# Moving the value projection behind the first scores, its bias to the residual rows, and dropping two matmuls on zeros, in an eight-core attention and mixture-of-experts block

## The chip, the cores and the metric

One Trainium2 chip, all 8 of its NeuronCores (two dies of four). Every core runs the same program on its own 512 of the 4 x 1024 tokens. The metric is the device time in microseconds of the slowest core.

## The reference, cut to what matters

```python
x = x + attn(layernorm(x))          # 16 heads of 8, 1024 keys, D = 128
x = x + ffn(layernorm(x))           # 2 shared experts, 8 routed, top 2, hidden 512
# in attn:
xn = layernorm_with_eps(x) * ln_g + ln_b
q, k, v = xn @ Wq + bq, xn @ Wk + bk, xn @ Wv + bv      # heads (16) x 8
w = softmax(q . k / sqrt(8)) over the keys
y = sum over keys of w * v
```

The weights w of one query and head sum to one, so a constant added to every row of v comes out as the same constant added to y.

## The kernel before, in words

A core first normalises all 1024 tokens of its batch (xn), turns them (xnT) and projects q for its own 512 tokens and k and v for all 1024. q and k are held as three bf16 parts each, and the six products of parts that matter are stacked along the contraction ("stacks"), so that one bf16 matmul gives a score of nearly float32. ScalarE writes part 0 and part 1 (L592 to L607), VectorE the remainders and part 2 (`remainder`, `part2`, L739 to L758); `parts_ready` counts the finished ones: q, k's first half, k's second half. For the first two pairs of heads TensorE gathers the stacks itself: `build(n)` (three matmuls on a matrix that picks rows), copied out by ScalarE (`keep_build`, L609). Builds 0 to 2 belong to pair 0, builds 3 to 5 to pair 1. The stacks of the other pairs go through DRAM.

Then there are 64 steps. `scores(n)` (L1084) writes 128 queries x 1024 keys for two heads into one of two PSUM slots; VectorE reduces it to maxima (`maxima`, L764, TENSOR_REDUCE of line 770). After four such steps (one unit) GpSimd joins the halves and splits the maxima in two bf16 rows (`split_max`, L507), and SyncE sends those rows by four small DMAs into the stacks (`send_rows`, L375), so that `shifted(s)` (L1102) gives the scores with their maxima subtracted. ScalarE takes exp, and `weigh(i)` (L1119) multiplies by v (`vst`), from step 6 on. TensorE's order is written out by hand: ten `scores` ahead (LEAD = 10), with builds 3 to 5 behind scores 0 to 2 and two matmuls on zeros (`keep_warm`) behind each of scores 3 to 9; then each step issues `scores(s+10)`, `shifted(s)` and `weigh`. Before the first build there are two more matmuls on zeros (WARM_STACKS).

GpSimd works through one list: memsets, the picks, the padding of `vst`, six pieces of weight splitting (`split_w`, W_BEFORE = 6; each expert takes four, lines 498 to 504), then `split_max(0)`, two pieces, `split_max(1)` and so on. VectorE's list at the start is: remainder 0, 1, part2 0, remainder 2, part2 1, take_v 0, part2 2, take_v 1, and then the maxima. `x_res` holds the residual rows; attention is added to them on VectorE in `norms2` (L801), after about 110 us. In PSUM the v projections use banks 5 and 6, which are later two of the three banks of `ring`; build 5 uses bank 5.

Of the kernel before, what the change touches and what calls it, by code (L numbers as in the profile page):

```python
# [24 lines left out]
ALU = mybir.AluOpType  # L25
# [3 lines left out]
P = 128  # L29
# [72 lines left out]
BUILD_BEHIND = (0, 1, 2)  # L102

DVE_TILES = (3, 2)
TWO_ONES = struct.unpack("f", struct.pack("I", 0x3F803F80))[0]
# [7 lines left out]

WARM_FIRST, WARM_STACKS, WARM_MAXIMA, WARM_STEP = 16, 2, 2, 1

# [58 lines left out]
def transformer_block(nc, x, consts, picks, w1, w2, out):  # L174
    with ExitStack() as ctx:
# [99 lines left out]

        q_place, k_places, v_places = bank[2], (bank[3], bank[4]), (bank[5], bank[6])
        build_places = (o_ps, bank[3], bank[4], o_ps, bank[4], bank[5])
# [32 lines left out]
        parts_ready = sem("parts_ready")  # L310
        v_ready = sem("v_ready")
        q_out = sem("q_out")
        k_out = sem("k_out")
# [149 lines left out]
        def _(pool):  # L463
# [60 lines left out]

            pool.wait_ge(consts_in, 16)
            for n in range(W_BEFORE):
                split_w(n)
# [38 lines left out]
        def _(act):  # L566
# [67 lines left out]

            A(loaded[:, 1:2], zeros[:, 0:1], ACT.Exp)
            for s in range(STEPS * UNITS):
                u, d = divmod(s, STEPS)
                for a in range(2):
                    m = 2 * s + a

                    if u >= PROBS_RING and a == 0:
                        act.wait_ge(pv_done, TILES * ((u - PROBS_RING) // 2) + 2 * (d + 1))
                    held(A(probs[:, u % PROBS_RING, 2 * d + a, :], ring[m % 3][:, :], ACT.Exp, scale=SCALE), s2_full, m + 1  # L643
                         ).then_inc(exp_done, 1)
                    if a == 0 and s >= COPY_O_BEHIND and (s - COPY_O_BEHIND) % (2 * STEPS) == 0:
                        copy_o((s - COPY_O_BEHIND) // (2 * STEPS))
# [25 lines left out]
        def _(dve):  # L672
# [74 lines left out]

            def take_v(i):
                shape = [P, TILES // 2, H, DH]
                held(V.tensor_tensor(vst[:, 4 * i:4 * i + 4, :, 0:DH], v_places[i].rearrange("p (t h d) -> p t h d", h=H, d=DH),  # L750
                                     matrix("bv").rearrange("p (h d) -> p h d", d=DH).unsqueeze(1).to_broadcast(shape),
                                     ALU.add), v_full, i + 1).then_inc(v_ready, 1)

            remainder(0)
# [3 lines left out]
            part2(1)  # L758
            take_v(0)
            part2(2)  # L760
            take_v(1)


# [25 lines left out]
            def norms2(g, part):  # L789
# [6 lines left out]
                if part == 0:  # L796
                    if g == 0:
                        dve.wait_ge(slot_read, STEPS * UNITS + 2)
                    else:
                        dve.wait_ge(norm_done, NORMALISED)  # L800
                    V.tensor_tensor(x_res[:, ts, :], x_res[:, ts, :], y_all[:, ts, :], ALU.add).then_inc(x1_done, 1)  # L801
                    return
# [229 lines left out]
        def _(pe):  # L1032
# [18 lines left out]
            for i in range(2):  # L1051
                held(mm(k_places[i], matrix("wk"), xnT[:, i * HALF:(i + 1) * HALF], start=True, stop=True), xnT_ready, i + 1
                     ).then_inc(qk_full, 1)
            for i in range(2):
                for t in range(4):
# [4 lines left out]
            def build(n):  # L1060
# [6 lines left out]
                if n == 3:  # L1067
                    pe.wait_ge(built, 1)
                elif n == 4:
                    pe.wait_ge(built, 3)  # L1070
                elif n == 5:
                    pe.wait_ge(v_ready, 1)
                for part in range(PARTS):
# [4 lines left out]

            keep_warm(WARM_STACKS, bank[1])
            for n in range(BUILDS):  # L1080
# [94 lines left out]
            for n in range(LEAD):  # L1175
                scores(n)

                if n in BUILD_BEHIND:
                    build(BUILDS + BUILD_BEHIND.index(n))
                elif n > BUILD_BEHIND[-1]:  # L1180
                    pe.wait_ge(built, BUILDS + 1)
# [137 lines left out]
```

## Time and profile before

| what | value |
|---|---|
| median of 3 runs | 191.1 us (191.0 to 191.29) |
| the profiled execution, its own time | 191.13 us |
| its span, core 4, the slowest | 189.6 us (cores 188.9 to 189.6) |
| TensorE / VectorE / ScalarE / GpSimd busy | 179.7 / 153.3 / 135.6 / 90.8 us |
| mean granted TensorE clock of core 4 | 0.841 |

A span runs from the first to the last instruction of a core; some 1.5 us lie around it. All times in the rows below are microseconds from the span's start. In a timeline a row is a run of instructions of one line: start, duration from first start to last end, engine, line, operation, output and input, count, and in brackets the idle time before it and what ended that. An instruction's start to the next one's start is often shorter than its duration, since the engines overlap the tail of one with the head of the next.

### The profile page before, as it was taken

Reading aid. Unit: us, or ns where it says so; the run is one execution under the profiler, and the core shown is the slowest. Engines: PE = TensorE matmul, PEld = TensorE weight load, DVE = VectorE, ACT = ScalarE, POOL = GpSimd, SP = SyncE. Lnnn points to the kernel's source line nnn. Section 1 sums busy time; section 2 is a strip of 40 time slices with the busy share of each in tenths; the row PEclk is TensorE's granted clock in tenths of the full one; section 3 lists DMA queues with packets and bytes.
Section 4 is the critical chain, followed back from the end, with each engine's and each line's share of the span. In section 5 each row is a group of like instructions: output and inputs, shape, how many; then the busy total and the mean of one; then the engine's idle time right before and its main releaser. Section 6 shows DMA issues by size and latency. Waiting matters only on the chain.

```text
span 189.6 us, 4326 instructions; the slowest of 8 cores (188.9 to 189.6 us)
## 1 busy us (share of the span) xinstructions
PE 179.7 (95%) x1426; PEld 102.2 (54%) x1426; DVE 153.3 (81%) x292; ACT 135.6 (72%) x288; POOL 90.8 (48%) x179
## 2 busy tenths in 40 slices
PE   6789998999999999999999999998999999999993
PEld 2254212333333333333334336878999988889992
DVE  1878999999998999999996724769969976496994
ACT  3167613988887888888887994865878796955960
POOL 7469877777667556666667500022223500053530
PEclk9998888888888888888888888888888888888999
DMA  4999702242222435220000000008000005200000
GB/s 97 245 304 350 271 4 64 63 115 64 64 63 66 114 73 146 36 84 0 4 2 4 0 3 2 0 2 225 0 0 3 3 3 148 73 0 3 0 28 28
DMA packets 18077, 13.07 MB, mean 69 GB/s; under 512 B 9896, under 2 KB 14088, under 8 KB 18056
## 3 DMA queue, kind: packets, MB, share of 16 engines
q1 hardware_dynamic: 18056, 12.80, 25.2%
q8 instruction: 11, 0.18, 0.4%
q14 instruction: 10, 0.08, 0.2%
HBM read 10.72 MB, written 2.05 MB: 67 GB/s over the span
## 4 chain that ended last, share of the span: by engine, by line
PE 80%; DVE 7%; DMA 4%; issue 3%; ACT 2%; SPq 1%; POOL 1%; POOLq 0%; DVEq 0%; ACTq 0%
PE o_ps L1128 22%; PE slot L1096 11%; PE ring L1112 10%; PE slot L1170 5%; PE slot L1173 5%; PE slot L1172 5%; PE ring L1219 5%; PE ring L1221 4%; PE ring L1222 4%; DMA x_res<-x 2%; DMA stacks<-mparts 2%; PE ring L1075 1%; DVE halfmax L770 1%; PE o_ps L1037 1%; PE slot L1136 1%
## 5 line engine op out<-in xcount | busy, mean ns | idle before, releaser
L643 ACT ACTIVATE probs<-ring 128x512 f32<-128x512 f32 x128 | 69.3, 596 | 16.9 <-PE ring L1112 16.3
L770 DVE TENSOR_REDUCE halfmax<-slot 128x2 f32<-128x1024 f32 x64 | 77.2, 1224 | 5.0 <-PE slot L1096 1.7
L1128 PE MATMUL o_ps<-probs,vst 128*32 128x256 f32 x512 | 46.2, 444 | 0.2 <-ACT o_all L623 0.2
L946 DVE TENSOR_TENSOR hid_low<-hid,hid_high 128x256 fp32r<-128x256 f32 (+1 forms) x68 | 37.1, 568 | 10.2 <-ACT hid_high L659 10.1
L654 ACT ACTIVATE hid<-slot,given 128x256 f32<-128x256 f32 (+1 forms) x68 | 32.4, 517 | 14.4 <-PE slot L1173 14.0
L1112 PE MATMUL ring<-stacks 64*128 64x256 bf16 x256 | 28.8, 302 | 0.7 <-DMA stacks<-mparts 0.7
L1096 PE MATMUL slot<-stacks 64*128 64x512 bf16 x128 | 28.0, 434 | 0.6 <-DVE halfmax L770 0.5
L517 POOL TENSOR_SCALAR negmax<-halfmax 128x1 f32<-128x1 f32 x64 | 17.6, 288 | 19.0 <-DVE halfmax L770 18.7
L549 POOL TENSOR_TENSOR acc<-acc,gated 128x256 f32<-128x256 f32 (+1 forms) x11 | 10.4, 941 | 29.2 <-DVE gated L969 29.2
L1219 PE MATMUL ring<-hid_high,w_high 128*128 128x256 f32 (+1 forms) x68 | 22.7, 333 | 1.2 <-DVE hid_low L946 1.2
L1096 PEld LDWEIGHTS slot<-stacks 64*128 64x128 bf16 x128 | 6.2, 93 | 31.8 <-issue 25.7
L659 ACT CAST hid_high<-hid 128x256 fp32r<-128x256 f32 (+1 forms) x55 | 23.3, 460 | 0.0
L1170 PE MATMUL slot<-rT_high,w_high 128*128 128x256 f32 (+1 forms) x68 | 22.8, 335 | 0.0
L1172 PE MATMUL slot<-rT_low,w_high 128*128 128x256 f32 (+1 forms) x68 | 22.0, 324 | 0.0
L1173 PE MATMUL slot<-rT_high,w_low 128*128 128x256 f32 (+1 forms) x68 | 22.0, 324 | 0.0
L1221 PE MATMUL ring<-hid_low,w_high 128*128 128x256 f32 (+1 forms) x68 | 21.9, 322 | 0.0
L1222 PE MATMUL ring<-hid_high,w_low 128*128 128x256 f32 (+1 forms) x68 | 21.9, 322 | 0.0
L1112 PEld LDWEIGHTS ring<-stacks 64*128 64x128 bf16 x256 | 15.7, 99 | 11.0 <-ACT probs L643 3.7
L1128 PEld LDWEIGHTS o_ps<-probs,vst 128*32 128x32 f32 x512 | 11.1, 113 | 16.0 <-ACT probs L643 10.2
L555 POOL TENSOR_SCALAR hid_high<-hid 128x256 fp32r<-128x256 f32 x13 | 6.3, 487 | 25.6 <-ACT hid L654 25.6
L1219 PEld LDWEIGHTS ring<-hid_high,w_high 128*128 128x128 f32 x68 | 14.4, 212 | 2.6 <-DVE hid_low L946 2.1
L1170 PEld LDWEIGHTS slot<-rT_high,w_high 128*128 128x128 f32 x68 | 14.7, 216 | 1.8 <-issue 1.2
(150 smaller groups left out, 230.2 us busy)
## 6 DMA issues: line engine op xcount, KB each, us to landing
w_raw<-w SPq DMA_DIRECT2D x20, 256.0 KB, 6.0
stacks<-scr SPq DMA_DIRECT2D x12, 144.0 KB
gate_in<-gates_scr SPq DMA_DIRECT2D x2, 640.0 KB, 5.7
stacks<-mparts SPq DMA_DIRECT2D x64, 0.5 KB, 2.2
picks_in<-picks SPq DMA_DIRECT2D x1, 768.0 KB, 8.5
gate_in<-gates_scr SPq DMA_DIRECT2D x2, 384.0 KB, 5.4
scr<-k_parts SPq DMA_DIRECT2D x1, 576.0 KB, 4.4
x_res<-x SPq DMA_DIRECT2D x2, 256.0 KB, 4.2
```

What stands on the lines that cost most here:

```text
L643: held(A(probs[:, u % PROBS_RING, 2 * d + a, :], ring[m % 3][:, :], ACT.Exp, scale=SCALE), s2_full, m + 1).then_inc(exp_done, 1)
L654: held(A(hid[:, n % 2, k, 0:size], up_ps[k][:, 0:size], ACT.Gelu, bias=column("b1", e * HCH + k)), up_full, HCH * n + k + 1).then_inc(gelu ...
L770: held(V.tensor_reduce(halfmax[:, u % MAX_RING, :, tile, of_keys], slots[n % SLOTS][:, :, :], AX.X, ALU.max, negate=True), s1_full, n + 1) ...
L946: ins = V.tensor_tensor(hid_low[:, n % 2, k, 0:size], hid[:, n % 2, k, 0:size], hid_high[:, n % 2, k, 0:size].bitcast(F32), ALU.subtract). ...
L1096: ins = mm(slots[n % SLOTS][:, a, :], qs[rows, p, g * QUERIES + tile:(g + 1) * QUERIES:GTILES], ks[rows, p, of_keys * HALF:(of_keys + 1) * ...
L1112: ins = mm(ring[m % 3][:, i * QUERIES:(i + 1) * QUERIES], ks[rows, p, c * P:(c + 1) * P], qs[rows, p, g * QUERIES:(g + 1) * QUERIES], star ...
L1128: last = mm(o_ps[VCOLS * h:VCOLS * (h + 1), 0:QUERIES], vst[:, c, head, :], probs[:, u % PROBS_RING, c // 2 * 2 + a, at], start=(c == 0), ...
L1170: ins = mm(up_ps[k][:, 0:size], high, rT_high[:, kind, cs], start=True, stop=False)
L1172: mm(up_ps[k][:, 0:size], high, rT_low[:, kind, cs], start=False, stop=False)
L1173: mm(up_ps[k][:, 0:size], low, rT_high[:, kind, cs], start=False, stop=True).then_inc(up_full, 1)
L1219: held(mm(result, high, hid_high[:, n % 2, k, 0:size], start=(k == 0), stop=False), low_done, HCH * n + k + 1)
L1221: mm(result, high, hid_low[:, n % 2, k, 0:size], start=False, stop=False)
```

## The change

- TensorE: the eight float32 matmuls on a half of the tokens that give v (there are two halves) no longer stand right behind the k projection. The first half stands behind scores 3, the second behind scores 5, each in the place of two matmuls on zeros. The second waits until build 5 has been copied out of bank 5.
- TensorE: the two matmuls on zeros ahead of the first build are gone, and build 5 no longer waits for v.
- v is taken out of PSUM by ScalarE, by two plain copies behind its load of the Exp table, where VectorE did it with the bias added.
- The bias of v is added to the core's own 512 residual rows by one GpSimd TENSOR_TENSOR (128 x 512 float32, in place in `x_res`), which stands ahead of the six pieces of weight splitting and waits for the first half of xn. VectorE's addition of attention to the residual rows waits for it.

```diff
+VALUES_BEHIND = (3, 5)
-WARM_FIRST, WARM_STACKS, WARM_MAXIMA, WARM_STEP = 16, 2, 2, 1
+WARM_FIRST, WARM_MAXIMA, WARM_STEP = 16, 2, 1
-        q_place, k_places, v_places = bank[2], (bank[3], bank[4]), (bank[5], bank[6])
+        q_place, k_places, v_places = bank[2], (bank[3], bank[4]), (bank[6], bank[5])
@@ gpsimd
             pool.wait_ge(consts_in, 16)
+            pool.wait_ge(xn_dve, 1)
+            pool.wait_ge(xn_act, 1)
+            G.tensor_tensor(x_res[:, 0:OWN, :], x_res[:, 0:OWN, :], matrix("bv").unsqueeze(1).to_broadcast([P, OWN, D]), ALU.add
+                            ).then_inc(bias_added, 1)
             for n in range(W_BEFORE):
                 split_w(n)
@@ scalar
             A(loaded[:, 1:2], zeros[:, 0:1], ACT.Exp)
+            for i in range(2):
+                held(nc.scalar.copy(vst[:, 4 * i:4 * i + 4, :, 0:DH], v_places[i].rearrange("p (t h d) -> p t h d", h=H, d=DH)),
+                     v_full, i + 1).then_inc(v_ready, 1)
@@ vector
             part2(1)
-            take_v(0)
             part2(2)
-            take_v(1)
@@ norms2
                         dve.wait_ge(slot_read, STEPS * UNITS + 2)
+                        dve.wait_ge(bias_added, 1)
@@ tensor
-            for i in range(2):
+            def values(i):
+                if i == 1:
+                    pe.wait_ge(built, BUILT * BUILDS)
                 for t in range(4):
                     at = (4 * i + t) * P
                     last = mm(v_places[i][:, t * P:(t + 1) * P], xnT[:, at:at + P], matrix("wv"), start=True, stop=True)
@@ build
-                elif n == 5:
-                    pe.wait_ge(v_ready, 1)
@@
-            keep_warm(WARM_STACKS, bank[1])
             for n in range(BUILDS):
                 build(n)
@@ the ten scores ahead
                 if n in BUILD_BEHIND:
                     build(BUILDS + BUILD_BEHIND.index(n))
+                elif n in VALUES_BEHIND:
+                    values(VALUES_BEHIND.index(n))
                 elif n > BUILD_BEHIND[-1]:
```

## Rows read from the trace of the kernel before

**Rows 1.** The page's part 4, core 4: shares of the chain that ended last.

```profile
PE 80%; DVE 7%; DMA 4%; issue 3%; ACT 2%; SPq 1%; POOL 1%; POOLq 0%; DVEq 0%; ACTq 0%
```

**Rows 2.** The chain in order of time, core 4: start, duration, what.

```profile
26.95 3.75 DMA stacks<-mparts
...
37.63 0.67 PE o_ps L1128 x8
```

**Rows 3.** Core 5: VectorE's timeline, and the chain at the first weigh.

```profile
18.62 21.98 DVE L770 TENSOR_REDUCE halfmax<-slot 128x2 f32<-128x1024 f32 x19 [0.91 <-PE slot L1096]
...
36.84 0.66 PE o_ps L1128 x8
```

**Rows 4.** TensorE's timeline, core 4.

```profile
1.88 6.08 PE L1037 MATMUL o_ps<-cold 128*128 128x512 bf16 x16 [1.88 <-DVE cold L675]
...
13.53 1.95 PE L1057 MATMUL ring<-given,xnT 128*128 128x128 f32 x16
...
17.55 0.95 PE L1075 MATMUL ring<-k_parts,pick 128*128 128x512 bf16 x3
18.43 0.44 PE L1096 MATMUL slot<-stacks 64*128 64x512 bf16 x2
...
22.23 0.44 PE L1096 MATMUL slot<-stacks 64*128 64x512 bf16 x2
...
23.23 0.44 PE L1096 MATMUL slot<-stacks 64*128 64x512 bf16 x2
```

**Rows 5.** VectorE's timeline, core 4.

```profile
15.52 0.69 DVE L746 TENSOR_TENSOR k_parts<-rest,k_parts 128x512 bf16<-128x512 f32 x1
...
16.72 0.69 DVE L746 TENSOR_TENSOR k_parts<-rest,k_parts 128x512 bf16<-128x512 f32 x1
...
18.91 12.94 DVE L770 TENSOR_REDUCE halfmax<-slot 128x2 f32<-128x1024 f32 x11 [0.91 <-PE slot L1096]
...
23.85 2.35 DVE L770 TENSOR_REDUCE halfmax<-slot 128x2 f32<-128x1024 f32 x2
24.98 2.35 DVE L770 TENSOR_REDUCE halfmax<-slot 128x2 f32<-128x1024 f32 x2
```

**Rows 6.** ScalarE's timeline, core 4.

```profile
15.64 0.62 ACT L600 CAST k_parts<-rest 128x512 bf16<-128x512 f32 x1 [0.41 <-DVE rest L741]
```

**Rows 7.** GpSimd's timeline, core 4.

```profile
15.55 1.13 POOL L498 TENSOR_SCALAR w_high<-w_raw 128x512 fp32r<-128x512 f32 x1
...
18.69 0.62 POOL L502 TENSOR_SCALAR w_high<-w_raw 128x512 fp32r<-128x512 f32 x1 [0.16 <-POOL w_low L500]
...
20.88 0.62 POOL L498 TENSOR_SCALAR w_high<-w_raw 128x512 fp32r<-128x512 f32 x1 [0.16 <-POOL w_low L504]
21.65 1.27 POOL L500 TENSOR_TENSOR w_low<-w_raw,w_high 128x512 fp32r<-128x512 f32 x1
22.90 0.58 POOL L517 TENSOR_SCALAR negmax<-halfmax 128x1 f32<-128x1 f32 x2
24.11 0.54 POOL L517 TENSOR_SCALAR negmax<-halfmax 128x1 f32<-128x1 f32 x2 [0.63 <-DVE halfmax L770]
24.81 0.20 POOL L521 TENSOR_SCALAR mparts<-negmax 128x4 bf16<-128x4 f32 x1 [0.16 <-POOL negmax L517]
```

**Rows 8.** Core 3: timelines of GpSimd, VectorE, TensorE, and the chain.

```profile
15.68 1.52 POOL L500 TENSOR_TENSOR w_low<-w_raw,w_high 128x512 fp32r<-128x512 f32 x1
...
16.60 1.16 DVE L746 TENSOR_TENSOR k_parts<-rest,k_parts 128x512 bf16<-128x512 f32 x1
...
17.90 0.95 PE L1075 MATMUL ring<-k_parts,pick 128*128 128x512 bf16 x3 [0.67 <-DVE k_parts L746]
...
27.26 3.29 DMA stacks<-mparts
```

**Rows 9.** Windows of core 4: PE, PEld, DVE, ACT, POOL busy, granted clock, DMA.

```profile
8.00:11.00 3.00, 1.15 (x9) 0.97 (x10) 2.54 (x9) 1.47 (x4) 0.00 (x0) 1.00 0.96 286
...
16.00:17.00 1.00, 1.00 (x5) 0.43 (x4) 1.00 (x3) 0.45 (x2) 0.85 (x2) 0.81 1.05 390
```

More of the change, by code:

```diff
@@ L311, in transformer_block @@
         v_ready = sem("v_ready")
+        bias_added = sem("bias_added")
         q_out = sem("q_out")
@@ L746, in part2 @@
                 held(V.tensor_tensor(at(2), rest[:, n, :], at(1), ALU.subtract), part1_done, n + 1).then_inc(parts_ready, 1)
[L748 to L752, printed above, removed]
             remainder(0)
```

## The prediction, made before the changed kernel was run

> **What bounds the kernel now.** I read the page's chain first: four fifths of the path that ends last is TensorE's [rows 1]. From the first `weigh` on TensorE hardly waits, so the question is only when it gets there. The chain in order of time says what sets that on core 4: the last of the four small DMAs that carry unit 0's maxima, issued at 26.95, lands 3.75 later at 30.70; `shifted(0)` follows at 30.84, and the first `weigh` starts at 37.63 [rows 2], 6.79 behind it. Whatever moves 37.63 moves the end.
>
> A second path runs beside that one. On core 5 the rows landed early, and the first `weigh` came at 36.84: there VectorE's maxima ran without a gap, 19 of them from 18.62 [rows 3]. So the maxima alone put the first `weigh` at their start plus 18.22. On core 4 they start at 18.91 [rows 5], which would give 37.13: this second path has 0.50 of slack. All the changed work lies ahead of 27 us, so I follow these two paths.
>
> **The change, part by part (core 4).**
>
> *The v projection leaves its place.* It held TensorE from 13.53 for 1.95 [rows 4], and with the two matmuls on zeros it stood ahead of build 0. What the first scores need is later, though: build 2 is the instruction ahead of `scores(0)` in TensorE's order, and starts at 17.55; `scores(0)` follows 0.88 later, at 18.43 [rows 4], and the first maximum 0.48 after that, at 18.91 [rows 5]. Build 2 needs part 2 of k's second half, VectorE's TENSOR_TENSOR at 16.72. That stands behind `take_v(0)`, whose input is ready at the end of ScalarE's cast, 15.64 + 0.62 = 16.26 [rows 6]. Without `take_v` it could start at 16.31 and be done at 17.00. That is the gain on offer: build 1 is freed too (its input, the op at 15.52, is done at 16.21 [rows 5], and ScalarE's copy of it is what `scores(0)` waits for), and `scores(0)` could move from 18.43 to about 18.10, by 0.33.
>
> *The bias on GpSimd takes that back.* The new TENSOR_TENSOR has no twin in the trace; the nearest row is the split's float32 TENSOR_TENSOR on 128 x 512, 1.27 when undisturbed [rows 7]. A bound below is the one-input form, 0.62; above, the slowest split of that kind with two inputs that I show, 1.52 [rows 8]. I take 1.27: same shape, same number of inputs. It starts where the first piece of splitting starts now, 15.55, and that piece took 1.13 where the same one later took 0.62 [rows 7]: it was held off 0.51 by VectorE's op of 15.52, which has two inputs in SBUF. So the bias runs until 15.55 + 0.51 + 1.27 = 17.33. What does VectorE do meanwhile? Core 3 shows it: GpSimd's TENSOR_TENSOR ran from 15.68 to 17.20, and VectorE's part 2, begun at 16.60, took 1.16 instead of 0.69; it ended 0.56 after GpSimd's, and build 2 started 0.14 after that, at 17.90 [rows 8]. On that core this was chance; in the changed kernel it is the rule, since the bias is under way on every core when part 2 becomes ready. It then ends at 17.33 + 0.56 = 17.89, build 2 starts at 18.03 instead of 17.55, and the first maximum comes 0.48 later, at 19.39. The bounds of the bias put this between −0.17 (0.62) and +0.73 (1.52).
>
> The Trainium skill has this as a rule, in GPSIMD Engine Reference, section Specifications: GpSimd's SBUF interfaces are shared with VectorE, and contend with VectorE's instructions that have two SBUF inputs. The rows of core 3 agree, with the 0.47 that part 2 lost. Without the rule or the row one would book the 0.33 as a gain.
>
> *The v projection behind scores 3 and 5.* A step of scores with two matmuls on zeros takes 23.23 − 22.23 = 1.00; one with the three of a build takes (22.23 − 18.43) / 3 = 1.27 [rows 4]. A matmul is thus 0.27, two are 0.54, and the scores 0.46. VectorE takes 24.98 − 23.85 = 1.13 for a maximum [rows 5]. The v projection took 1.95, less some 0.15 of tail, for both halves, at the full clock; its new place has a granted clock of 0.81 [rows 9]. Half of it is then 0.90 / 0.81 = 1.1, and the step 0.46 + 1.1 = 1.55. Counted from the start t of scores 3: the maximum 3 starts at t + 0.48, the next could at t + 1.61, but scores 4 only starts at t + 1.55, so it starts at t + 2.03; the one after at t + 3.16; scores 6 starts at t + 1.55 + 1.00 + 1.55 = t + 4.10, its maximum at t + 4.58, where without the projections it would be t + 0.48 + 3 x 1.13 = t + 3.87. VectorE runs dry twice, 0.7 in all. Bounds: at the full clock the step is some 1.3 and the loss 0.2; if each half simply cost 1.1 − 0.54 with no slack it is 1.1. I take 0.7.
>
> *Sum of the maxima's path:* +0.48 (start) + 0.7 (dry) − 0.5 (slack) = +0.7; first `weigh` at 38.3.
>
> *The rows' path.* The first piece of splitting follows the bias at about 17.2 and lets VectorE's waiting op go first, another 0.5. The six pieces take, undisturbed, 2.19 (18.69 to 20.88) twice and 2.02 (20.88 to 22.90) [rows 7]: 6.40 in all, so `split_max(0)` starts at 17.2 + 0.5 + 6.40 = 24.1 instead of 22.90. Its second part, at 24.11 now behind 0.63 of idle time, starts 0.57 behind the first, at 24.7; maximum 3, ending 0.48 later than now, asks for 24.59. So GpSimd ends last, and the maxima are split at 25.4 instead of 24.81, +0.6. The last small DMA is then issued at 27.5. Its landing is the unknown: 3.75 on core 4, 3.29 on core 3, whose DMA was issued 0.31 later and which landed at about the same time as core 4's [rows 2, 8]. With 3.29 the rows are there at 30.8 (+0.1), with 3.75 at 31.3 (+0.6). This path asks for a first `weigh` at 37.7 to 38.3, the maxima's for 38.3. Not all of a shift there reaches the end: core 5's 0.79 ahead of core 4 at the first `weigh` is 0.5 at the end (189.1 against 189.6). I take +0.6.
>
> *Costed at nothing:* ScalarE's two copies (it is idle from 24.5 until `shifted(0)`; without that cover 1.2), VectorE's wait for the bias (met 90 us earlier; nothing is queued behind it for long), the wait of the second half of v for build 5 (copied out at about 23.5, some 1 us ahead), the removed zeros (TensorE is not the last to be ready; at most 0.5 if it were). SyncE's queue gets nothing new; behind unit 0's rows stand the stacks of pair 2, due at 38.2, some 8 us later. GpSimd has idle time in every later unit (0.63 of 4 steps alone at 24.11) and catches up in unit 1.
>
> The slowest core's profiled time was 191.13, its span 189.6; the runs' median is 191.1, so I put the sum on that: 191.1 + 0.6 = 191.7.
>
> **Rivals.**
>
> 1. *Not slower: VectorE gets the port first, or TensorE's clock stays up.* If part 2 isn't held, the first maximum is at 18.58, the maxima's path gives 18.58 + 18.22 + 0.7 = 37.5, and the rows' path still has the bias on GpSimd: 15.55 + 0.51 + 1.27, then 6.40, about 0.05 later than now once the first pieces, no longer held off (0.51 + 0.43 now), are counted. That is 191.1 to 191.2. It decides if part 2 ends before 17.2. Against it: rows 8. The other half: the granted clock is 0.81 by 16 [rows 9], after more than 4 us of gapless projections. With less work there the fall may come later. At 1.00 until 26 us the three steps with builds shrink from 1.27 to VectorE's 1.13, and the dry time to 0.2: 0.48 − 0.42 + 0.2 − 0.5 is below zero, and the rows decide, +0.1 to +0.6. The Trainium skill, TensorE: Matmul & The Clock Gate, Part 1, calls this a peak-current limit that all-zero operands don't trip; by it the dropped zeros change nothing, but the moved projection may. Chance of either: 0.27, 191.2.
>
> 2. *TensorE falls to its lower level.* Between the k projection (ends 13.7) and build 2 TensorE now has 1.6 of work in 4.3. If it drops to 1.2 GHz, its matmuls run as the first sixteen did, 6.08 / 16 = 0.38 [rows 4], against 0.27 in the steps. Each of four steps grows by 0.12 x 4 = 0.5, less what hides: +1.5 on top, 193. For it: the gap is new. Against: between 8 and 11 TensorE was busy 1.15 of 3.0, and the granted clock stayed at 1.00 [rows 9]; the projections behind it ran at its full 2.4 GHz (four passes of 128 columns in 0.22). Chance 0.08.
>
> 3. *Faster.* The rows land quickly, as on core 5, 0.8 earlier, on the slowest core as well, and the port doesn't matter: then the maxima's path decides at 37.0 to 37.4, 190.7. Chance 0.10.
>
> **How the numbers follow.** Forecast 0.55. A run of this kernel can tell 0.2%, 0.38 us, from no change. The forecast's own spread (+0.2 to +1.1) lies mostly above 0.38: slower 0.50 from it and 0.07 from rival 2; same 0.05 and 0.21 from rival 1, with 0.02 more; faster 0.10 and 0.05 of rival 1's. The range drops most of rival 2 and the tail of rival 3: 190.8 to 192.6.
>
> **What would show it.** Right: part 2 of k's second half lasts 1.3 or more, and ends 0.56 behind the bias; build 2 at 18 and the first maximum at 19.1 to 19.4; VectorE idle behind maxima 3 and 5; `split_max(0)` at 24, without idle time ahead of its second part; first `weigh` near 38.2. Wrong: part 2 at 0.69, the first maximum ahead of 18.7, a granted clock of 1.00 beyond 16 us, or rows that land before 30.3.

## The result, and the profile after

The changed kernel took 179.96 us (median of 6 runs, 178.0 to 181.27), the kernel before beside it 191.19 (6 runs, 191.0 to 192.21): a ratio of 0.938, 95% interval 0.932 to 0.944. The forecast was 191.7, in a range of 190.8 to 192.6. It missed by 11.7 us, and on the wrong side.

One thing has to be said before any number below can be read. In a given run some cores carry a granted TensorE clock of 0.81 for nearly the whole kernel and others 1.00, always both cores of a pair (0-1, 2-3, 4-5, 6-7), and one such pair sets the slowest core. How many pairs it is differs from run to run and is here the effect itself, so the medians below are over all runs; only the ratios leave out runs in which one die lags.

The page of the changed kernel (core 7, the slowest); in the row PEclk each digit is the granted clock in a fortieth of the span:

```profile
span 177.6 us, 4316 instructions; the slowest of 8 cores (174.8 to 177.6 us)
...
PE 161.8 (91%) x1420; PEld 95.4 (54%) x1420; DVE 149.9 (84%) x290; ACT 135.5 (76%) x290; POOL 93.1 (52%) x180
...
PEclk9969999999999999999999999999999999999999
...
PE 52%; DVE 28%; issue 6%; DMA 5%; ACT 4%; SPq 2%; POOL 2%; POOLq 1%; DVEq 0%; ACTq 0%
...
L773 DVE TENSOR_REDUCE halfmax<-slot 128x2 f32<-128x1024 f32 x64 | 73.0, 1218 | 1.6 <-PE slot L1101 1.3
```

The chain was 80% TensorE [rows 1]; now it is 52%, and VectorE's maxima have come in. TensorE's busy time fell from 179.7 to 161.8 with 1420 matmuls recorded where there were 1426. The six that are missing are the matmuls on zeros that the change leaves out, some 1.6 by the prediction's 0.27 each. The rest is the same work at another clock. The stretches of the kernel before, core 4, and of the changed one, core 7 (busy time and count of TensorE, its weight loads, VectorE, ScalarE, GpSimd, then granted clock, DMA share, GB/s):

```profile
core 4: us, PE busy (x) PEld busy (x) DVE busy (x) ACT busy (x) POOL busy (x), PEclk, DMA share, GB/s
40.00:80.00 40.00, 39.55 (x432) 13.79 (x428) 37.29 (x32) 33.90 (x66) 25.74 (x61) 0.81 0.31 75
...
177.00:188.00 11.00, 9.22 (x73) 8.40 (x71) 9.30 (x21) 5.98 (x18) 2.63 (x4) 1.00 0.04 12
```

```profile
core 7: us, PE busy (x) PEld busy (x) DVE busy (x) ACT busy (x) POOL busy (x), PEclk, DMA share, GB/s
16.00:17.00 1.00, 0.00 (x0) 0.00 (x0) 1.00 (x2) 0.94 (x2) 1.00 (x3) 1.00 0.85 322
40.00:80.00 40.00, 38.88 (x488) 14.63 (x481) 39.78 (x36) 38.33 (x74) 29.41 (x70) 1.00 0.37 98
```

Between 40 and 80 us the changed kernel issues 488 matmuls where the one before issued 432, and VectorE takes 36 maxima in 39.78 busy us instead of 32 in 37.29: TensorE has stopped being the bound, and VectorE is. The window 16:17 answers to [rows 9], which had 0.81. In the kernel before the clock is back at 1.00 in the window 177 to 188, near the end. So the time did not come from the 20 us in which the diff works. It came from a clock that did not fall there, and then stayed up for the next 160 us.

The start itself, on core 0, VectorE, GpSimd and TensorE in three timelines:

```profile
15.25 2.02 DVE L757 TENSOR_TENSOR k_parts<-rest,k_parts 128x512 bf16<-128x512 f32 x2
18.59 9.27 DVE L773 TENSOR_REDUCE halfmax<-slot 128x2 f32<-128x1024 f32 x8 [1.32 <-PE slot L1101]
```

```profile
14.61 1.09 POOL L532 TENSOR_TENSOR x_res<-x_res,given 128x512 f32<-128x512 f32 x1
15.67 1.06 POOL L501 TENSOR_SCALAR w_high<-w_raw 128x512 fp32r<-128x512 f32 x1
```

```profile
17.41 0.81 PE L1081 MATMUL ring<-k_parts,pick 128*128 128x512 bf16 x3 [0.21 <-DVE k_parts L757]
...
21.38 0.39 PE L1101 MATMUL slot<-stacks 64*128 64x512 bf16 x2
21.70 1.16 PE L1065 MATMUL ring<-given,xnT 128*128 128x128 f32 x8
22.79 0.39 PE L1101 MATMUL slot<-stacks 64*128 64x512 bf16 x2
```

VectorE's two ops on k take 2.02 together, where the same two took 0.69 each in [rows 5]; the maxima start at 18.59, and VectorE does not run dry behind the v projections: a step with half of v is 22.79 − 21.38 = 1.41 at the full clock.

Not every core is that clean. Core 4 of the changed kernel, windows of TensorE (busy, count, granted clock, DMA share, GB/s):

```profile
16.00:17.00 1.00, 0.91 (x3) 0.82 1.02 377
17.00:18.00 1.00, 0.35 (x2) 0.50 1.05 390
18.00:22.00 4.00, 4.00 (x12) 0.50 1.03 361
```

That is rival 2's mechanism, TensorE's 1.2 GHz, on one core: its first maximum comes at 19.69, and its span is 177.4 where cores 0, 1, 3 and 5 have 174.8 to 175.2. On core 7 the projections themselves ran at 0.50 (11.0 to 13.5), span 177.6. These two are what separates the slowest core from the rest now.

### The profile page after: what moved, and what is told of

The parts are those of the page before. It is cut to its first block, busy times and chain, and to the rows that moved or that the text cites. A ratio compares the mean times of both kernels' runs of the same rounds, so it can differ in the third digit from the quotient of the medians.

```text
span 177.6 us, 4316 instructions; the slowest of 8 cores (174.8 to 177.6 us)
## 1 busy us (share of the span) xinstructions
PE 161.8 (91%) x1420; PEld 95.4 (54%) x1420; DVE 149.9 (84%) x290; ACT 135.5 (76%) x290; POOL 93.1 (52%) x180
## 4 chain that ended last, share of the span: by engine, by line
PE 52%; DVE 28%; issue 6%; DMA 5%; ACT 4%; SPq 2%; POOL 2%; POOLq 1%; DVEq 0%; ACTq 0%
PE o_ps L1133 14%; DVE halfmax L773 14%; PE ring L1117 6%; PE slot L1101 6%; PE ring L1226 4%; PE slot L1175 3%; PE slot L1178 3%; PE slot L1177 3%; PE ring L1228 3%; PE ring L1229 3%; DVE hid_low L950 3%; DMA x_res<-x 3%; DMA stacks<-scr 2%; ACT hid L665 2%; DVE gated L973 1%
## 5 line engine op out<-in xcount | busy, mean ns | idle before, releaser
L773 DVE TENSOR_REDUCE halfmax<-slot 128x2 f32<-128x1024 f32 x64 | 73.0, 1218 | 1.6 <-PE slot L1101 1.3
L1133 PE MATMUL o_ps<-probs,vst 128*32 128x256 f32 x512 | 40.1, 390 | 0.3 <-ACT o_all L631 0.2
L1101 PE MATMUL slot<-stacks 64*128 64x512 bf16 x128 | 25.0, 387 | 2.6 <-DVE halfmax L773 1.6
L1117 PE MATMUL ring<-stacks 64*128 64x256 bf16 x256 | 25.8, 270 | 0.1
L1101 PEld LDWEIGHTS slot<-stacks 64*128 64x128 bf16 x128 | 6.3, 93 | 28.2 <-issue 15.3
L1175 PE MATMUL slot<-rT_high,w_high 128*128 128x256 f32 (+1 forms) x68 | 21.2, 312 | 0.0
L1178 PE MATMUL slot<-rT_high,w_low 128*128 128x256 f32 (+1 forms) x68 | 20.5, 302 | 0.0
L1177 PE MATMUL slot<-rT_low,w_high 128*128 128x256 f32 (+1 forms) x68 | 20.5, 302 | 0.0
L1228 PE MATMUL ring<-hid_low,w_high 128*128 128x256 f32 (+1 forms) x68 | 20.5, 302 | 0.0
L1133 PEld LDWEIGHTS o_ps<-probs,vst 128*32 128x32 f32 x512 | 10.6, 108 | 13.5 <-issue 11.6
L1226 PEld LDWEIGHTS ring<-hid_high,w_high 128*128 128x128 f32 x68 | 12.9, 190 | 3.9 <-DVE hid_low L950 3.3
L503 POOL TENSOR_TENSOR w_low<-w_raw,w_high 128x512 fp32r<-128x512 f32 x10 | 13.2, 1318 | 1.5
```

Of the source, the lines that this page charges most:

```text
L773: held(V.tensor_reduce(halfmax[:, u % MAX_RING, :, tile, of_keys], slots[n % SLOTS][:, :, :], AX.X, ALU.max, negate=True), s1_full, n + 1) ...
L1101: ins = mm(slots[n % SLOTS][:, a, :], qs[rows, p, g * QUERIES + tile:(g + 1) * QUERIES:GTILES], ks[rows, p, of_keys * HALF:(of_keys + 1) * ...
L1117: ins = mm(ring[m % 3][:, i * QUERIES:(i + 1) * QUERIES], ks[rows, p, c * P:(c + 1) * P], qs[rows, p, g * QUERIES:(g + 1) * QUERIES], star ...
L1133: last = mm(o_ps[VCOLS * h:VCOLS * (h + 1), 0:QUERIES], vst[:, c, head, :], probs[:, u % PROBS_RING, c // 2 * 2 + a, at], start=(c == 0), ...
L1175: ins = mm(up_ps[k][:, 0:size], high, rT_high[:, kind, cs], start=True, stop=False)
L1177: mm(up_ps[k][:, 0:size], high, rT_low[:, kind, cs], start=False, stop=False)
```

## The experiments

All runs, by set. Each set ran on one chip, with the kernel before beside it, and the sets ran on chips of their own; of the first it isn't known whether it is one of the others. A pair is counted as fallen when both its cores show a mean granted clock below 0.88 (they show 0.81 to 0.87; the others 0.95 to 1.00). A few pairs lie at 0.92 to 0.945, are not counted as fallen, and stand in brackets.

| kernel | median us (range, runs) | fallen pairs |
|---|---|---|
| before, first set | 191.19 (191.0 to 192.21, 6) | not counted |
| the change, first set | 179.96 (178.0 to 181.27, 6) | 0 of 24 |
| before, second set | 191.08 (190.55 to 193.32, 31) | 105 of 124 |
| e1_zeros_back | 192.52 (191.58 to 194.11, 10) | 36 of 40 |
| e2_v_in_place | 190.83 (190.44 to 191.36, 10) | 33 of 40 |
| e3_zeros_for_v | 191.75 (191.36 to 192.79, 10) | 34 of 40 |
| e4_gap_in_before | 193.36 (192.76 to 194.35, 11) | 39 of 44 |
| before, third set | 191.65 (190.78 to 192.36, 11) | 25 of 44 |
| e5_fetch_later | 197.49 (188.77 to 197.75, 4) | 4 of 16 |
| e6_pause_then_v | 194.39 (182.25 to 196.47, 6) | 10 of 24 |
| e7_bias_later | 181.45 (178.86 to 192.47, 7) | 3 of 28 |
| e8_zeros_between_builds | 191.7 (179.52 to 194.71, 8) | 10 of 32 |
| before, fourth set | 192.5 (190.9 to 193.26, 11) | 30 of 44 |
| e9_changed_again | 192.06 (180.43 to 193.42, 8) | 8 of 32 |
| e10_fewer_first_zeros | 183.74 (181.07 to 192.13, 4) | 1 of 16 (2) |
| e11_pause_in_k | 181.04 (179.62 to 184.72, 6) | 0 of 24 |
| before, fifth set | 190.95 (190.57 to 191.92, 11) | 39 of 44 |
| e12_pause_bias_zeros | 179.57 (178.35 to 181.49, 6) | 0 of 24 |
| e13_pause_bias | 180.02 (179.15 to 181.54, 6) | 0 of 24 |
| e14_pause_in_before | 178.54 (178.15 to 180.09, 4) | 0 of 16 |
| before, sixth set | 191.37 (190.71 to 192.61, 7) | 22 of 28 |
| e15_pause_in_before_again | 178.20 (177.71 to 182.31, 4) | 0 of 16 (2) |
| e16_pause_behind_q | 180.95 (178.2 to 183.78, 5) | 0 of 20 (3) |
| e17_short_pause | 191.34 (190.79 to 193.51, 6) | 18 of 24 |
| e18_pause_ahead_of_q | 192.27 (192.09 to 193.41, 5) | 9 of 20 (1) |

The kernel before had at least one fallen pair in each of the 71 runs of sets two to six. Its cores tell the price of one: those of fallen pairs have a median span of 189.0 to 189.3 in every set, the others 176.3 to 177.2. Of these others, the ones with a mean clock of at least 0.995 (58 cores) have medians of 174.9 to 175.1; the rest lost clock elsewhere.

**Which part of the change does it? e1 to e4.**

e1, the changed kernel with its two matmuls on zeros put back:

```diff
+            keep_warm(2, bank[1])
             for n in range(BUILDS):
                 build(n)
```

> The changed kernel with the two matmuls on zeros put back ahead of the first build; v stays behind scores 3 and 5. Theory: what keeps the granted clock at 1.00 is the v projection's absence, real float32 work, ahead of the builds. Then the zeros change nothing: clock 1.00, about 180 us. Rival (the zeros are what kept TensorE gapless and let the clock fall): clock 0.84, about 190 us or more.

192.52, ratio 1.0025 (0.9972 to 1.0078), 36 of 40 pairs fallen, as many in a hundred as of the kernel before. With two matmuls on zeros behind the k projection nothing of the 12 us is left, against the expectation. In its profiled run the clock of core 0 falls between 14.5 and 14.75, when TensorE has been idle since the zeros ended at 13.82.

e2, the kernel before with the two zeros left out and v where it was:

```diff
-            keep_warm(WARM_STACKS, bank[1])
             for n in range(BUILDS):
```

> The kernel before with only the two matmuls on zeros ahead of the first build taken out; v stays where it was. Theory: the clock still falls to 0.81 near 16 us, because 4.4 us of float32 projections run without a gap; 191 us. Rival: the gap of some 0.3 us suffices, clock 1.00, about 180 us.

190.83, ratio 0.9954 (0.9904 to 1.0004), 33 of 40. Leaving out the zeros alone isn't enough on this chip.

e3, the changed kernel with eight matmuls on zeros in the place that v left:

```diff
+            keep_warm(8, bank[1])
             for n in range(BUILDS):
                 build(n)
```

> The changed kernel with eight bf16 matmuls on zeros of 512 columns, about 1.8 us, in the place that v left. TensorE is then busy there, on zeros. Theory (what matters is work on real numbers): clock 1.00, about 180 us, perhaps steadier, as TensorE does not drop to its lower level in the gap. Rival (what matters is that TensorE pauses at all): clock 0.84, about 190 us.

191.75, ratio 1.0024 (0.9981 to 1.0066), 34 of 40. This reads as if TensorE's work behind the k projection matters, and zeros count in it. But it isn't shown: the change itself did not run on this chip, so e1 and e3 can be compared with it only across chips. The nearest is e9 below, on a chip where 30 of 44 pairs of the kernel before fell, and 8 of 32 of the changed one's. The Trainium skill, TensorE: Matmul & The Clock Gate, Part 1, calls the 13/16 clock a peak-current limit that takes a whole die and that all-zero operands don't trip. The pairs that fall singly speak against the first, and there the measurement decides. e1 and e3 (70 of 80 pairs) beside the change (0 of 24, and 8 of 32 in e9) suggest that zeros added to float32 work count after all, as far as chips can be compared; no run here has zeros alone.

e4, the kernel before with a pause behind v and the zeros:

```diff
             keep_warm(WARM_STACKS, bank[1])
+            pe.wait_ge(parts_ready, 3)
```

> The kernel before with one wait more: TensorE starts the first build only when the third group of parts is ready, some 17.2 us, a gap of about 1.4 us behind the v projection and the zeros. Nothing is moved. Theory (the moved v work matters): clock falls to 0.81 all the same, and the time is 191.1 plus about 1 us, 192. Rival (a pause ahead of the builds is what matters): clock 1.00, about 181 us.

193.36, ratio 1.0081 (1.0043 to 1.0119), 39 of 44. Windows of TensorE, core 0:

```profile
14.00:14.50 0.50, 0.50 (x7) 1.00 1.01 320
14.50:15.00 0.50, 0.50 (x7) 0.86 0.94 340
...
15.50:16.00 0.50, 0.29 (x2) 0.81 0.96 336
...
18.00:21.00 3.00, 3.00 (x10) 0.60 1.07 385
```

The clock had fallen between 14.5 and 15, ahead of the pause, which starts at 15.8. So a gap at that place is too late, and all it brings is the 1.2 GHz behind it (0.60 between 18 and 21), some 2 us.

**What sets it off, and what do the other parts do? e5 to e8.**

e5, the kernel before with the first weight fetches held back until k's last parts are made:

```diff
+            sp.wait_ge(parts_ready, 3)
             for e in range(FETCHED_EARLY):
                 fetch(e)
```

> The kernel before, but SyncE issues the ten early weight fetches only when all parts are ready (about 17 us), so the DMA engines are quiet during the projections. Theory A (what makes the granted clock fall near 15 us is TensorE alone, busy without a pause from 11 us): clock 0.84 again. Theory B (TensorE and the full DMA traffic together): clock 1.00 at 16 us. The weight splitting waits for the fetches, so the time is some 5 us worse at an equal clock: 196 by A, 185 by B.

197.49, with 4 of 16 pairs fallen. Cores that had not fallen took 181 to 185 in the profiled run, 4 to 8 more than the 177 of such cores in the kernel before, and the fallen pair 195 and 195.8. Fewer pairs than before's 25 of 44, but in four runs of a kernel whose start is another; whether the DMA traffic has a part in it stays open.

e6, the kernel before without the two zeros, and with a pause between k and v:

```diff
+            pe.wait_ge(parts_ready, 2)
             for i in range(2):
                 for t in range(4):
                     at = (4 * i + t) * P
@@
-            keep_warm(WARM_STACKS, bank[1])
```

> The kernel before without the two matmuls on zeros, and with TensorE pausing between the k projection and the v projection until k's first half is split (16.2 us). The work ahead of the builds is all there, but cut in two, 2.6 and 1.8 us long. Theory (the fall needs a stretch without a pause from 11 us beyond 13.7 us): clock 1.00, and 180 us plus 1 to 2 us for the later v. Rival (the amount of work ahead of the scores matters, wherever it lies): clock 0.84, 193.

194.39, 10 of 24 pairs: in five of six runs the two pairs of cores 4 to 7, and in the sixth none. Core 4, TensorE's timeline and its windows:

```profile
12.94 1.02 PE L1052 MATMUL ring<-xnT,given 128*128 128x512 f32 x2
16.62 1.60 PE L1058 MATMUL ring<-given,xnT 128*128 128x128 f32 x10 [2.65 <-DVE k_parts L746]
```

```profile
14.50:15.00 0.50, 0.00 (x0) 1.00 0.94 311
15.00:15.50 0.50, 0.00 (x0) 0.96 1.15 336
15.50:16.00 0.50, 0.00 (x0) 0.81 1.06 295
```

The clock falls while TensorE is idle. Nothing that it does after 14 us can be the cause of that; what it did before is the same q and k projection that the changed kernel has too. So q and k alone can be enough, and what stands behind them can at most make the fall more frequent. The changed kernel stands close to the edge rather than far from it, which e8 and e9 bear out.

e7, the changed kernel with the bias on GpSimd behind `split_max(0)`:

```diff
-            pool.wait_ge(xn_dve, 1)
-            pool.wait_ge(xn_act, 1)
-            G.tensor_tensor(x_res[:, 0:OWN, :], ...).then_inc(bias_added, 1)
             for n in range(W_BEFORE):
                 split_w(n)
@@
                 split_max(u)
+                if u == 0:
+                    pool.wait_ge(xn_dve, 1)
+                    pool.wait_ge(xn_act, 1)
+                    G.tensor_tensor(x_res[:, 0:OWN, :], ...).then_inc(bias_added, 1)
```

> The changed kernel with the bias on GpSimd moved behind the split of unit 0's maxima, where VectorE reads PSUM. Theory (GpSimd's two-input op holds up VectorE's part 2 of k): part 2 of k's halves takes 0.7 each again instead of 2.0 to 2.3 for both, the first maximum comes 0.5 to 0.9 earlier, and as the maxima now set the pace the time falls by as much, 0.3 to 0.5%. The first piece of splitting may hold up VectorE by 0.3 instead. Rival (part 2 is not what the first scores wait for): no change.

181.45, ratio 0.938 (0.9287 to 0.9473), 3 of 28. Core 0, VectorE:

```profile
15.23 1.46 DVE L758 TENSOR_TENSOR k_parts<-rest,k_parts 128x512 bf16<-128x512 f32 x2
18.17 2.36 DVE L774 TENSOR_REDUCE halfmax<-slot 128x2 f32<-128x1024 f32 x2 [1.48 <-PE slot L1102]
```

Without the bias the pair of ops takes 1.46 in place of 2.02, and the first maximum comes 0.42 earlier: the port is held as forecast. On other cores the splitting pieces moved up into the bias's place, and stretched the two to 2.35 (core 3) and 2.60 (core 5). For the slowest core the order on GpSimd was worth nothing that can be measured.

e8, the changed kernel with two matmuls on zeros between builds 0 and 1:

```diff
             for n in range(BUILDS):
                 build(n)
+                if n == 0:
+                    keep_warm(2, bank[1])
```

> The changed kernel with two matmuls on zeros between build 0 and build 1, in a pause of 0.8 us. Theory (some cores of each run fall to 1.2 GHz because TensorE is too idle there): no core falls below 1.00 between 16 and 24 us, and the median goes from 180.0 to about 178. Rival (these zeros too bring the fall to 0.81): 191 or more.

191.7, 10 of 32 pairs, with 174.6 to 179.5 on the cores of the profiled run whose clock stayed up, and 189.4 and 189.5 on cores 6 and 7. Those two fell at 15.2 and 15.0, ahead of the added zeros (15.85 on core 7), so this run says nothing about them. It says that the changed start can fall by itself, which e9 shows directly. What the zeros were meant to prevent came all the same: core 0 stood at 0.50 from 18 to 21.

**The changed kernel once more, and two ways to be further from the edge: e9 to e11.**

e9 is the changed kernel as it is, on another chip.

> The changed kernel as it is, again. In the runs so far the granted clock fell for pairs of cores (0 and 1, 2 and 3, ...), both or neither; the changed kernel had no fallen pair in 24, two kernels with the same start (the bias later, zeros between the builds) 3 of 28 and 10 of 32 on another chip. Theory (the change makes the fall rare, and how rare depends on the chip): at most 30% of the pairs fall, and a run without a fallen pair takes 178 to 181 us. Rival (those two edits brought the fall back): none falls here on any chip.

192.06 in the median, 180.43 in one run of eight; the kernel before beside it 192.5. One pair had fallen in six of the runs, two in one, none in one. The clock of each core in the profiled run:

```profile
core 0: 176.2 us, clock 1.000
...
core 5: 177.4 us, clock 1.000
core 6: 190.1 us, clock 0.843
core 7: 189.9 us, clock 0.842
```

Core 6, windows of TensorE:

```profile
14.00:14.50 0.50, 0.00 (x0) 1.00 1.01 328
14.50:15.00 0.50, 0.16 (x1) 0.96 1.07 365
15.00:15.50 0.50, 0.50 (x3) 0.81 1.20 291
...
174.00:175.00 1.00, 1.00 (x11) 0.92 0.00 0
```

This is the same program as in the first set, where no pair of 24 fell. One pair of four is enough to lose all of the gain: the metric is the slowest core. The 0.938 of the result is therefore true of that chip, and not of every chip.

e10, the kernel before with 6 instead of 16 matmuls on zeros at the very start:

```diff
-WARM_FIRST, WARM_STACKS, WARM_MAXIMA, WARM_STEP = 16, 2, 2, 1
+WARM_FIRST, WARM_STACKS, WARM_MAXIMA, WARM_STEP = 6, 2, 2, 1
```

> The kernel before with 6 instead of 16 matmuls on zeros at the very start; all else as before. TensorE then starts the projections at 1.2 GHz, where they take twice as long but draw less at a time. Theory (it is the burst of projections at 2.4 GHz on both cores of a pair that lets the clock fall): few pairs fall although v is in place, and such runs take 180 to 183. Rival (a long stretch without a pause is enough at either level): 0.84 as before, 193.

183.74, ratio 0.946 (0.9273 to 0.9647), 1 of 16 pairs. v and the two zeros stand where they stood, but on seven of the eight cores of the profiled run TensorE goes through q and half of k at 1.2 GHz. Core 0, against 1.03 for the same two matmuls in the kernel before:

```profile
11.07 1.97 PE L1050 MATMUL slot<-xnT,given 128*128 128x512 f32 x2
12.83 1.70 PE L1052 MATMUL slot<-xnT,given 128*128 128x512 f32 x2
```

A slower start is a faster kernel: the projections lose 1.6 us, and the clock's fall stays away in all but one of 16 pairs (two more are in brackets).

e11, the changed kernel with one wait inside the k projection, which stops TensorE for 0.9 us:

```diff
             for i in range(2):
+                if i == 1:
+                    pe.wait_ge(part0_done, 2)
                 held(mm(k_places[i], ...
```

> The changed kernel, with the projection of k's second half held until part 0 of k's first half is written (a pause of some 0.8 us at 12.6). Theory (the length of the unbroken burst that starts at 10.8 decides): no pair falls on any chip; the time without a fallen pair is that of the changed kernel plus 0.3 to 0.8 us. Rival (pauses do not matter at that scale): as many fallen pairs as the changed kernel in the same job.

181.04, ratio 0.9411 (0.9299 to 0.9522), 0 of 24 where the changed kernel had 8 of 32 in the same set.

**Is the change needed at all? e12 to e14.**

e12 is e11 with e7's order and e8's zeros; e13 is e11 with e7's order alone; e14 is the kernel before with nothing but the wait of e11, so v in its old place, the bias on VectorE and all zeros there:

```diff
             for i in range(2):
+                if i == 1:
+                    pe.wait_ge(part0_done, 2)
                 held(mm(k_places[i], ...
```

> The changed kernel with three edits: the pause ahead of k's second half, the bias behind unit 0's maxima, two matmuls on zeros between builds 0 and 1. Theory (the burst from 10.8 on decides, zeros behind 15 us do not; fewer cores drop to 1.2 GHz near 18 us): no fallen pair, 177.5 to 180 us, the best so far. Rival (closer packing brings the fall back): fallen pairs in most runs, 191.

> The same without the zeros: the pause ahead of k's second half and the bias behind unit 0's maxima. Theory: no fallen pair; first maximum 0.5 to 1.0 earlier than with the pause alone, so 179 to 181, with single cores that drop to 1.2 GHz near 18 us as in the changed kernel. Rival: fallen pairs as in the changed kernel on its last chip, 8 of 32.

> The kernel before with the same pause ahead of k's second half and nothing else: v and the zeros stay where they were, 0.8 us later. Theory (the length of the unbroken burst): the burst behind the pause is k's second half, v and the zeros, 3.1 us, longer than the changed kernel's 2.6; some pairs fall, fewer than before, so most runs still take 191. Rival A (any pause near 12.6 does it): no pair falls, 180. Rival B (the total work counts): all fall as before, 192.

179.57, 180.02 and 178.54, ratios 0.9375 (0.9322 to 0.9427), 0.9429 (0.937 to 0.9487) and 0.9354 (0.9292 to 0.9415), and no fallen pair of 64, beside 39 of 44 for the kernel before. e14 is the shortest edit and not slower than either; that some pairs of it would still fall, as expected, did not happen. TensorE's timeline on its core 4, and the row PEclk of its page:

```profile
11.80 1.02 PE L1054 MATMUL slot<-xnT,given 128*128 128x512 f32 x2
13.70 1.10 PE L1054 MATMUL ring<-xnT,given 128*128 128x512 f32 x2 [0.87 <-ACT k_parts L595]
14.63 1.95 PE L1059 MATMUL ring<-given,xnT 128*128 128x128 f32 x16
```

```profile
PEclk9999999999999999999999999999999999999999
```

Its first maximum is at 20.45, 1.54 later than before, and most of that reaches the end. Cores with a mean clock of at least 0.995 have a median span of 176.2 here and 176.1 in e15, against 174.9 to 175.1 in the kernel before: the pause costs a core whose clock stays up some 1.2 us. From 13.70 up to build 0, at 16.84, the same instructions follow each other about as closely as from 12.67 in the kernel before; what is new is the 0.87 ahead of them. Behind build 0 TensorE then waits for VectorE twice, 0.43 and 0.39, from 17.65 on. The kernel before had fallen on this core at 15.4, which the 1.03 of delay would move to 16.4, so these two waits come too late to be what prevents it.

**Again, and where the pause has to be: e15 to e18.** e15 is e14 on another chip. The others move the pause:

```diff
# e16: both halves of k wait for part 0 of q
+            pe.wait_ge(part0_done, 1)
             for i in range(2):
                 held(mm(k_places[i], ...
# e17: only k's second half waits for part 0 of q, which is nearly done
+                if i == 1:
+                    pe.wait_ge(part0_done, 1)
# e18: q waits for all of xnT, so that all projections start 1.1 us later
-            held(mm(q_place, ..., xnT_ready, 1)
+            held(mm(q_place, ..., xnT_ready, 2)
```

> The kernel before with the pause ahead of k's second half, again, on whatever chip this job gets. Theory (a pause inside the first projections holds the clock at full): no fallen pair, 178 to 180. Rival (the chip of the last job was a mild one): fallen pairs, 191.

> The kernel before with the pause behind q instead: both halves of k wait for part 0 of q (about 12.7 us), and k, v and the zeros follow unbroken for 4 us. Theory A (what counts is how much TensorE does up to about 14 us, wherever the pause is): no or few fallen pairs, 179 to 181. Theory B (the length of the longest unbroken stretch): most pairs fall, 192.

> The kernel before with k's second half waiting only for part 0 of q, a pause of 0.1 to 0.2 us. Theory A (the amount of work up to 14 us): most pairs fall, 191. Theory B (any break): none falls, 178.

> The kernel before with q waiting for both halves of xnT: the projections start about 1.1 us later, at 12.0, and run unbroken to the builds. Theory A (what counts is what lies in a certain stretch of time near 11 to 14 us): few pairs fall, 180. Theory B (the unbroken burst counts from its own start): pairs fall as before, 1.1 us later, 192.

e15 gave 178.20, and 0 of 16 again. e16, where the pause of 0.9 stands between q and k and 4 us of unbroken work follow it, gave 180.95 and 0 of 20, so how long TensorE runs unbroken isn't by itself what decides: on its core 4 it does so from 12.54 to 18.0, at 1.00 throughout, while core 4 of the kernel before, which starts at 10.94, falls at 15.4. e17 stops TensorE for 0.2 us only, and 18 of 24 pairs fell: 191.34. e18 has the pause ahead of the projections: 192.27, with a fallen pair in every run. In its profiled run core 0 went through the projections at 2.4 GHz, from 12.21, and fell at 16.4; cores 3 to 7 had dropped to 1.2 GHz ahead of or in them, and none of those fell there (pair 2-3, of which one core dropped, neither). So of the pauses that were tried the 0.9 within the projections kept the clock up through the start, at either of two places, and the 0.2 did not; the one ahead of them only shifted the fall, unless it brought the lower level.

e18 also showed a fall in another place. Its core 4 ran the projections at 1.2 GHz, and its clock then stayed up until 127; windows of TensorE:

```profile
12.00:15.00 3.00, 3.00 (x4) 0.50 1.00 324
121.00:122.50 1.50, 0.51 (x4) 1.00 0.65 197
122.50:127.00 4.50, 4.50 (x39) 1.00 0.77 167
127.00:128.00 1.00, 1.00 (x10) 0.91 0.00 0
128.00:183.00 55.00, 52.40 (x319) 0.81 0.09 25
```

At 122.5 TensorE starts the experts, without a gap, out of a stretch in which it was busy a third of the time, and at 127.5 the clock falls. Its span was 183.5. The bracketed pairs of the table have the same mean clock, 0.92 to 0.945, and spans of 179.5 to 184; by it they probably fell there as well, but only this one was seen in a profile.

## Why the prediction was wrong, by its own steps

- *"The granted clock is 0.81 by 16", and it stays so: the step that failed.* The sum took the clock of [rows 9] as given, and rival 1 priced a clock that "stays up" only "until 26 us", at +0.1 to +0.6. It assumed that the fall would come a little later. It stayed away for the whole kernel, on all 48 cores of the first set's runs, and that is worth 189.1 − 176.9, some 12 us, for each pair. The rows for this price were in the profile before: mean clock 0.841 with TensorE at 80% of the chain. If a trigger stands among the changed instructions, what it costs must be read over all the time it holds. e9 and e14 show that this is where the time came from: with the clock down on one pair the changed kernel is at 192.06 (e9), and with the clock up the kernel before is at 178.5 (e14).
- *The bias holds VectorE's part 2: right.* Core 6 of e9 shows it at the fallen clock for which it was forecast, GpSimd and VectorE:

```profile
15.28 1.62 POOL L532 TENSOR_TENSOR x_res<-x_res,given 128x512 f32<-128x512 f32 x1
```

```profile
15.27 2.18 DVE L757 TENSOR_TENSOR k_parts<-rest,k_parts 128x512 bf16<-128x512 f32 x2
18.95 5.03 DVE L773 TENSOR_REDUCE halfmax<-slot 128x2 f32<-128x1024 f32 x4 [1.50 <-PE slot L1101]
24.41 2.36 DVE L773 TENSOR_REDUCE halfmax<-slot 128x2 f32<-128x1024 f32 x2 [0.44 <-PE slot L1101]
27.07 5.75 DVE L773 TENSOR_REDUCE halfmax<-slot 128x2 f32<-128x1024 f32 x5 [0.30 <-PE slot L1101]
```

  The bias ends at 16.90, and the second op at 17.45, 0.55 behind it (forecast 0.56). Build 2 starts at 17.59, 0.14 later as forecast, but ahead of the forecast's 18.03: the bias started at 15.28, not 15.55, and took 1.62 with its hold (forecast 0.51 + 1.27); left alone on core 0 it took 1.09, not 1.27. The start of the maxima moved by 18.95 − 18.62 = +0.33 against the same core before, where +0.48 was forecast. The Trainium skill, GPSIMD Engine Reference, section Specifications, says that GpSimd's SBUF interfaces are shared with VectorE and contend with its instructions that have two SBUF inputs. The 0.55 here and e7's 1.46 against 2.02 agree with it.
- *VectorE runs dry behind scores 3 and 5, 0.7: right at the fallen clock.* The two gaps above are 0.44 + 0.30 = 0.74; the step with half of v took 1.66 there (scores start at 22.34 and at 24.00), where 1.55 was forecast. At the full clock the gaps are gone: on core 0 eight maxima from 18.59 stand without one.
- *First `weigh` +0.7 and end +0.6: right in sign, too small.* The first `weigh` comes at 38.34 on core 6 of e9 against 37.41 on the same core before, +0.9. Fallen cores end at 190.2 there (median), against 189.3 before in that set: +0.9 as well. The size thus holds, to 0.3, where its clock holds; the path holds in part. The forecast had the maxima set it, with unit 0's rows level at most. On core 7 the chain runs through the maxima, as forecast (five of them, from 27.06). On core 6 `shifted(0)` starts at 30.87 without waiting for its rows, and it is the rows of unit 1 that come late, behind a DMA issue on SyncE of 1.46 where the others of that unit that the chain shows took 0.52 and 0.55:

```profile
31.49 1.46 SPq L386
...
33.64 2.01 DMA stacks<-mparts
```

  They land at 35.65, and `shifted(4)` starts at 35.78. The prediction named neither that issue nor unit 1's rows.
- *Rival 2, TensorE's 1.2 GHz: it happens, on single cores* (core 4 above, at 18 to 22). The chance of 0.08 was for a whole kernel; as it is, it costs the core that it hits some 2 us (177.4 against 175.2). It isn't bound to the gap that v left: in e17, which has v in its place, core 1 has it too, in the projections (span 178.0, against 174.7 of core 0). In e14's profiled run no core has it (mean clocks 0.996 to 1.000).
- *The range.* It was built from costs ahead of 27 us alone, so no bound in it could reach a change of clock in the other direction.

What stays open: what in the projections is counted so that a pair falls, which of the two parts of the change, the moved v or the missing zeros, does how much (no chip ran the change beside e1, e2 or e3), whether the work of the other engines has a part in it, and why chips differ (0 of 24 and 8 of 32 for one program, 57% to 89% of pairs for the kernel before). Pair 0-1 in e17's profiled run and pair 2-3 in e18's, each with one core at 1.2 GHz in the projections and the other at 2.4, stayed up; two cases suggest that both cores are needed, and no run was made for it. Nor was the pause's length tried between 0.2 and 0.9.

## What to carry to other kernels

Look at the granted clock of every core, and at where it changes, before anything else. If it falls in or near the stretch that an edit touches, forecast both branches, the fall kept and the fall gone, each with its price over all the time that the clock stays down; and for a dense start try a pause of a microsecond within it, which here was worth 6.5% for one line, more than the change itself, whose 6.2% on one chip was nothing on another. Where the clock stays up without it, such a pause only costs: some 1.2 us here. Ask of such a result how many pairs of cores fell, and on which chips, not only for a median.

## What the runs showed of the hardware that was not expected

- The granted clock of 0.81 lies between TensorE's two levels (0.50, 1.2 GHz, and 1.00, 2.4 GHz), and comes for two neighbouring cores together. In the 126 runs of the changed and the tried kernels and in 71 of the kernel before no core fell with its partner left up.
- It goes again by itself, and not when the work thins: on core 7 before it held from 15.3 to 175.6, on core 6 of e9 from 14.9 to 174.4, on core 0 of e18 from 16.4 to 177.3, each about 160 us. In the windows shown, core 6 of e9 had 11 matmuls in the microsecond in which the clock rose.
- It can come when TensorE has been idle for more than a microsecond (e6).
- Between 11 and 12.5 us the granted clock of e10's core 0 is recorded as 1.00 while two of its matmuls take 1.97 together, for the 1.03 of others: there the durations tell, not the record.
- 1.00 instead of 0.81 is 23% more clock, and a core's span became 6.5% shorter (189.1 to 176.9), since VectorE's maxima (1.22 each, 64 of them) are next in line: they are 14% of the changed kernel's chain.
